# Attention, one chunk of columns: value groups issued in pairs and the blocks of maxima dealt anew over the iterations

**Profiler page.** One profiled execution on the slowest core, in us unless ns is written; L12 is line 12 of the kernel. 1 busy time (PEld: TensorE's weight loads), 2 busy tenths in 40 slices (PEclk: granted clock), 3 DMA queues, 4 the chain that ended last, 5 costly groups with the idle time before them and its releaser, 6 DMA issues. The chain is left out here.

```text
span 6406.9 us, 97757 instructions
## 1 busy us (share of the span) xinstructions
PE 5721.2 (89%) x24940; PEld 1841.9 (29%) x24940; DVE 5248.7 (82%) x6580; ACT 4329.3 (68%) x6867; POOL 4955.2 (77%) x3376
## 2 busy tenths in 40 slices
PE   5999999999999999999999999848888888888878
PEld 2222222222222222222222222213333333333335
DVE  7777777777777777777777777459999999999986
ACT  3777766777777677777777777546666666666633
POOL 2888887888888788888888888518778877877851
PEclk8999999999999999999999999969999999999989
DMA  1000000000000000000000000014444444444421
GB/s 57 0 1 1 0 1 1 1 1 0 1 1 0 1 1 0 1 1 1 1 0 1 1 0 1 8 50 141 144 143 141 141 143 145 144 140 145 143 79 53
DMA packets 80645, 293.46 MB, mean 46 GB/s; under 512 B 6741, under 2 KB 8704, under 8 KB 79872
## 3 DMA queue, kind: packets, MB, share of 16 engines
q1 hardware_dynamic: 78988, 289.68, 13.0%
q10 hardware_dynamic: 1396, 0.70, 0.0%
HBM read 279.87 MB, written 10.49 MB: 45 GB/s over the span
## 5 line engine op out<-in xcount | busy, mean ns | idle before, releaser
L370 POOL TENSOR_TENSOR prob_sums<-prob_sums,probs 128x512 f32<-128x512 f32 x2560 | 3254.9, 1271 | 532.9 <-ACT probs L508 355.9
L508 ACT ACTIVATE probs<-scores,qk_scale 128x512 f32<-128x512 f32 x4096 | 2494.1, 689 | 989.0 <-PE scores L569 960.7
L398 DVE TENSOR_REDUCE block_max<-ring 128x1 f32<-128x512 f32 x4096 | 2601.8, 685 | 621.5 <-PE ring L548 611.8
L548 PE MATMUL ring<-k_stack,q_stack 96*128 96x512 f16 x4096 | 1568.3, 389 | 124.6 <-DVE k_stack L409 81.7
L1190 POOL TENSOR_TENSOR l_state_c<-l_state,l_bc_rows 128x1024 f32<-128x1024 f32 x512 | 1203.3, 2359 | 401.6 <-DVE l_state L1152 391.8
L582 PE MATMUL out_acc<-probs,v_tiles 128*32 128x512 f32 x8192 | 1478.6, 606 | 37.9 <-POOL prob_sums L370 30.6
L569 PE MATMUL scores<-q_stack,k_stack 98*128 (+1 forms) x4096 | 1402.1, 383 | 42.9 <-DVE q_stack L419 22.3
L583 PE MATMUL out_acc<-probs,ones_sq 128*1 128x512 f32 x2560 | 1308.2, 592 | 0.0
L1152 DVE TENSOR_TENSOR_SCAN l_state<-l_decay,l_h_in 128x1024 f32<-128x1024 f32 x512 | 1170.2, 2285 | 16.6
L970 PE MATMUL l_y_acc<-l_state_c,l_ident 128*128 128x512 f32 x2048 | 1021.7, 634 | 179.2 <-POOL l_state_c L1190 179.1
L1082 ACT ACTIVATE l_decay<-l_delta,l_A 128x504 f32<-128x504 f32 x1024 | 669.8, 706 | 377.5 <-DVE l_state L1152 229.3
(11 more groups left out here) (220 smaller groups left out, 3945.7 us busy)
## 6 DMA issues: line engine op xcount, KB each, us to landing
l_bc_rows<-l_bc_dram SPq DMA_DIRECT2D x256, 1024.0 KB, 5.2
x_all<-in_x SPq DMA_DIRECT2D x4, 2048.0 KB, 14.9
out<-out_tile SPq DMA_DIRECT2D x32, 256.0 KB, 2.0
l_bc_dram<-l_bc_rank SPq DMA_DIRECT2D x32, 64.0 KB, 4.9
conv_wt<-in_l_wt SPq DMA_DIRECT2D x1, 576.0 KB, 4.3
conv_wr<-in_l_wr SPq DMA_DIRECT2D x1, 576.0 KB, 5.2
qk_w<-in_qk_w ACTq DMA_DIRECT2D x1, 256.0 KB
l_w_in<-in_l_w_in SPq DMA_DIRECT2D x1, 256.0 KB
```

The costliest lines, as they stand in the source:

```text
L370: nc.gpsimd.tensor_tensor(PA[:, q, :], src(0) if i == 0 else PA[:, q, :], src(e), ALU.add).then_inc(sum_done, 1)
L398: nc.vector.reduce_max(M8[:, n % DT, n // DT:n // DT + 1], bank, AX.X).then_inc(free, 1)
L508: nc.scalar.activation(P[:, j % NP, k, :], S[:, 2 * (j % 2) + k, :], ACT.Exp, scale=t.qk_scale[:, 1:2]).then_inc(exp_done, 1)
L548: m = nc.tensor.matmul(bank, QS[nh % 2][0:96, bass.ds(nc_ * CH + (n % DT) * 128, 128)], KS[nh % 2][0:96, (n // DT) * CH:(n // DT + 1) * CH ...
```

**Old kernel.**

| | before |
|---|---|
| median of 3 runs | 6411.29 us (6409.67 to 6411.52) |
| the profiled execution | 6408.69 us, span 6406.9 us |
| PE / DVE / ACT / POOL busy, whole span | 89% / 82% / 68% / 77% |
| PE / DVE / ACT / POOL busy, 2300 to 3300 us (inside the attention) | 947.65 / 780.68 / 736.45 / 849.59 us of 1000 |
| granted TensorE clock in that stretch | 0.99 |

**Computes.**

```python
def _L0_conv_ref(x, gn_w, gn_b, qkv_w, qkv_b, proj_w, proj_b):
    ...
    B, C, H, W = x.shape          # 4, 128, 64, 64
    nh = NUM_HEADS                # 4
    hd = C // nh                  # 32
    xn = group_norm(x, gn_w, gn_b)
    qkv = jnp.einsum('oc,bchw->bohw', qkv_w, xn) + qkv_b[None, :, None, None]
    qkv = qkv.reshape(B, 3, nh, hd, H * W)
    q, k, v = (qkv[:, 0], qkv[:, 1], qkv[:, 2])
    attn = jnp.einsum('bhcd,bhce->bhde', q, k) * C ** (-0.5)
    attn = jax.nn.softmax(attn, axis=-1)
    out = jnp.einsum('bhde,bhce->bhcd', attn, v).reshape(B, C, H, W)
    out = jnp.einsum('oc,bchw->bohw', proj_w, out) + proj_b[None, :, None, None]
    return out + xn
```

**Modification.** Three tables change. Groups of values that stood alone, in iterations 3, 4, 6, 7, 9, 10, 12, 14 and 15, now stand two in a row in 4, 7, 10 and 13; group 8 leaves iteration 15, where it stood ahead of the rows, for the start of the following chunk, where it runs just ahead of group 9. The 32 blocks of maxima are dealt anew; at most three stand in one iteration, where up to four did. Which products are formed, and the number of instructions, stay.

```diff
-        slot_at = {3: (0,), 4: (1,), 6: (2,), 7: (3,), 9: (4,), 10: (5,), 12: (6,), 14: (7,), 15: (8,)}
-        slot_late = {0: (9,), 2: (10,)}
-        peaks = (3, 1, 3, 3, 4, 1, 3, 2, 1, 4, 3, 0, 3, 1)
+        slot_at = {4: (0, 1), 7: (2, 3), 10: (4, 5), 13: (6, 7)}
+        slot_late = {0: (8, 9), 2: (10,)}
+        peaks = (3, 3, 3, 2, 3, 2, 2, 3, 1, 3, 3, 0, 3, 1)
```

**Predicted.** TensorE's in-order queue was taken to bound the attention. Savings of 97 us from merges and 26 from the covered copy, less 77 in waits, gave 46 us faster: 6365 us, between 6285 and 6430.

**Effect.** Change in run time: +0.78%.

The changed kernel takes 6461.32 us (6458.65 to 6464.91, 4 runs) against 6411.41 us: ratio 1.0078, 95% interval 1.0063 to 1.0093. It is slower by 50 us. The forecast was 6365 us.

What follows compares the result with a forecast made beforehand.

Steps and rivals of the forecast that it cites:

- four merges: TensorE's queue in the attention: each new pair of value groups saves 0.19 us, 0.76 us a chunk, 97 us in 128 chunks.
- the covered copy of the rows: Behind the rows: two groups cover the copy the next scores wait for, about 0.2 us a chunk, 26 us saved.
- The waits that the change adds: TensorE's waits for freed banks and the key split: together 77 us given back.
- the early part: Without group 0 in iteration 3, TensorE reaches blocks of maxima sooner and waits for VectorE to free banks: 0.3 us a chunk.
- the wait for the key split: Iteration 12: group 6 no longer covers this wait, 0.63 us a chunk before the change, which may grow by 0.3.
- rival of 6450 us: Iterations 3 and 12: moved groups hid whole waits, each costing about 0.9 us; chunk grows some 0.3 us; chance slower 0.25.

**Why the prediction was wrong.**

The prediction said 6365 us, 46 us faster, by a sum of a saving of 97 us from four merges, 26 us from the covered copy of the rows, and 77 us given back in waits. Measured: 6461.32 us, 50 us slower.

**Main cause.** TensorE makes the blocks of maxima into a ring of three PSUM banks, and VectorE reduces them and frees the banks. In a chunk (one of 128 stretches of about 31 us and 16 iterations that make up the attention) the change took 0.87 us out of TensorE's own queue and added 1.26 us of net waits for VectorE. This is the mean of the 72 chunks for which it was added up; 30.21 us became 30.60 there, which is 28 of the 56 us that the attention grew by. That the added waits belong to VectorE was shown by shortening its 4096 reductions to half of their columns in both kernels: the same change then gained 109 us (6329.02 against 6220.11 us), with the queue's saving still 0.83 us and the added waits down to 0.15.

**The merges: right, in mechanism and nearly in size.** A value group is four narrow float32 matmuls in a row among the f16 score matmuls. The prediction had each new pair of groups save one way in and out, 0.19 us, 0.76 us a chunk; the queue without waits fell by 0.87 us, from 27.68 to 26.81, or by 0.74 us when whole groups are the unit. A pair takes 1.85 us from its first matmul to the next f16 one, two lone groups took 0.99 each and one more way in. The Trainium skill, in TensorEngine Tiling (Array Packing), Key Properties, states that a change of tiling mode drains TensorE. The trace agrees with it as far as it shows: each time the queue goes from full-width matmuls to the 32-column groups and back it pays about 0.2 us more than within its kind. No run here tells a drain from the other things that change there, such as the step from float16 to float32.

**The covered copy of the rows: right.** The next chunk's scores wait for a copy of the row of maxima, and with group 8 moved two groups stand behind the making of that row and cover the copy. Forecast 0.2 us a chunk, measured 0.26: the wait of the next scores behind the rows went from 0.26 to nothing.

**The waits that the change adds: this step failed.** The prediction put them at 0.6 us a chunk: 0.3 for banks that VectorE frees too late in the early part, and 0.3 for the wait for the key split, VectorE's part in making the next head's keys. Apart from the rows, whose gain is counted above, the waits grew by 1.52 us (1.26 + 0.26), two and a half times as much. Three parts:

- *The key split in iteration 12.* There a block of maxima waits for the bank that holds the next head's keys, until VectorE has split them. Group 6 stood ahead of this block, and the prediction let the wait grow by 0.3 us when it went behind it, without a working for that size. A group that stands ahead of a blocked matmul hides its whole length: with groups 6 to 8 alone moved, on the kernel before, the wait went from 0.56 to 1.64 us, and with group 6 put back in the changed kernel from 1.20 to 0.12, both times by the 1.08 us that the group takes in the queue. In time that was 45 us more than before (6454.98 us), and 25 us less than the changed kernel (6435.9 us). In the whole change the wait grew by 0.64 us, since the pair 4, 5 now stands between the matmul that makes the keys and the blocked one, where group 4 stood ahead of both, and covers a part again (with groups 6 to 8 alone moved the wait is 1.64 us, with the first three pairs too 1.20). VectorE's queue adds little: the split stands behind a block that TensorE makes only after that pair, but ScalarE's part, which the split needs too, ends just 0.3 us ahead of that block's reduction. With the next head's keys made one iteration earlier ScalarE was done over 2 us ahead of the split, and the wait stayed at 1.20 us, for then only the block was in the way.
- *The start of the chunk.* Iteration 1 waits 0.64 us where it waited 0.01. Three blocks in each of the first three iterations need 0.61 us of VectorE apiece and 0.22 us of TensorE; 13 reductions run without a gap. The prediction allowed 0.3 us for all of the early part, and gave as its reason that group 0 had left iteration 3. It is the new dealing of the blocks over the iterations that makes this wait: with it alone, and the groups where they were, iteration 1 waits as long and the kernel was 54 us slower.
- *Where a group has gone.* In iteration 9, which group 4 has left, TensorE comes sooner to the blocks and to the matmul that makes the next keys, while VectorE works through five reductions in a run; they wait 0.52 us more. With the new dealing alone, group 4 still in its place, this wait was not there. Iterations 6 and 2 together wait 0.06 more, and iteration 10 waits 0.31 less. The prediction had no term for any of it.

**What was not seen: the loop has two sides.** The prediction called TensorE's in-order queue the bound and asked only what new waits it would meet. It did not ask what VectorE does while a pair runs. Three banks give it at most 3 x 0.61 = 1.83 us of work; from the last block ahead of a pair to the first one behind it pass 2.17 us, and the next reduction starts 0.43 us after that. VectorE therefore idles 0.86, 0.79 and 1.31 us behind the three pairs of the chunk that was looked at, against 0.30 to 0.60 behind a lone group in the kernel before. Moving the groups raised VectorE's waits for blocks from 627.3 to 741.5 us with the new dealing, and from 640.0 to 781.0 us when the first three pairs alone were made with the old one. That this lost time comes back on TensorE as the next full ring is argued from these rows; in time, the three pairs cost 83 us with the old dealing (6538.17 against 6454.98 us), and with the new one moving the groups gave 3 us, no more than the spread. It also explains why the halves do not add up: the dealing that fills VectorE early costs 54 us alone, but with the pairs it is what keeps the rows from being late; the pairs with the old dealing took 6538.17 us, 77 us more than the whole change.

The Trainium skill, in PSUM — Partial Sum Buffer under Engine vs sequencer instructions, states that VectorE's queue is strictly first in, first out and that matmuls start in program order. The traces agree: with the next head's keys made one iteration earlier the split waited for the block ahead of it in VectorE's queue though its own input was ready, and every score matmul waits behind a blocked matmul of maxima.

**The other side.** The prediction's rival of 6450 us, in which groups 6 and 0 hide whole waits, was close in size, and right about group 6. It deserved more than 0.25: a stretch with VectorE at 78% and TensorE at 95%, linked by three buffers, can't be costed as a queue of TensorE alone.

What stays open: how the 50 us divide between the key split, the start of the chunk and the idle behind the pairs. The parts are not additive (54, 128 and together 50 us), so no single share was shown. Nor was it worked out which waits grew in the 56 chunks outside the balance, which hold half of the loss.

**What to carry to other kernels.**

Two engines that hand tiles through a small ring are one loop: before work is gathered into a longer stretch on one of them, compare that stretch, and the time from a tile's start to its use, with the ring's depth times the other's time for one tile, here 2.17 + 0.43 against 1.83 us. What is longer is idle time on the second engine, and can use up the saving on the first. The product is an upper bound of what the ring holds: behind lone groups, 1.30 + 0.43 us, VectorE still idled 0.30 us or more, since the ring was not full: in the chunk shown 1.43 us of work was left to it when the last block ahead of the group began. In an in-order queue ask also what a moved block was covering: an instruction ahead of a blocked one is free while it waits, the same one behind it is not.

A schedule of this kind should be judged by moving both tables together: the groups as the change has them cost 128 us with the old dealing and 50 with the new one, and neither number could be had from the other.

**What the runs showed of the hardware.**

- A reduction of 128 x 512 float32 from PSUM on VectorE follows the one before it after 0.60 us, one of 128 x 256 after 0.33 us (5th percentile of the distances), while the rows show 0.68 and 0.42 us for one: half of the columns do not halve the time, and the length in a row is more than what the queue pays.
- In a group of four float32 matmuls, three of 32 columns and one of a single column, that stand in different columns of the array, each of the two records follows after 0.43 us. The cost of going in and out, about 0.2 us, is the same for one group (0.31 + 0.99 us) and for two (0.32 + 1.85 us).
- A matmul or group that stands in TensorE's queue ahead of one that waits costs nothing as long as the wait lasts: moving a group of 1.08 us behind it, or back, changed the wait by 1.08 us both times (0.56 to 1.64, 1.20 to 0.12).
